# Attention of a GNN + FFN kernel: the softmax denominators' products laid over four column quarters of TensorE

### What does this kernel compute?

```python
def _attention(x, Wqkv, Wproj):
    B, T, D = x.shape                                    # 1, 1250, 768
    qkv = (x @ Wqkv).reshape(B, T, 3, H, HD)             # H = 12, HD = 64
    q, k, v = (qkv[:, :, 0], qkv[:, :, 1], qkv[:, :, 2])
    scores = jnp.einsum('bqhd,bkhd->bhqk', q, k) * jnp.float32(HD) ** (-0.5)
    attn = jax.nn.softmax(scores, axis=-1)
    out = jnp.einsum('bhqk,bkhd->bqhd', attn, v).reshape(B, T, D)
    return out @ Wproj
```

### What does the change do?

The two bits of `p` (hi, lo) times the two heads are four products with ones per slot. Each now has 32 output columns, in a quarter of the array of its own, and writes a quarter of `DEN`: quarters 0 and 1 hold the sums over `p_hi` of the two heads, quarters 2 and 3 those over `p_lo`. Once per block DVE adds the lower 64 partitions of the copy to the upper 64, takes the reciprocal on 64 partitions, and multiplies `value` in four instructions of 32 partitions each. `inverse` and `value` shrink from 512 to 418 columns, and `both` (64 partitions) is new.

```diff
+    QUARTER = P // 4
+        both = sb("both", [2 * QUARTER, WIDE], F32)
+        halves_added = sem("halves_added")
 ...
+        def add_halves(dve, nb):
+            w = BLOCKS[nb % len(BLOCKS)][1]
+            dve.wait_ge(den_copied, nb + 1)
+            if nb >= 1:
+                dve.wait_ge(value_ready, nb)
+            dve.tensor_tensor(both[:, 0:w], inverse[0:2 * QUARTER, 0:w], inverse[2 * QUARTER:P, 0:w], ALU.add
+                              ).then_inc(halves_added, 1)
 ...
         def finish_value(dve, nb):
             w = BLOCKS[nb % len(BLOCKS)][1]
-            dve.wait_ge(den_copied, nb + 1)
-            dve.reciprocal(inverse[:, 0:w], inverse[:, 0:w]).then_inc(inverse_ready, 1)
+            add_halves(dve, nb)
+            dve.wait_ge(halves_added, nb + 1)
+            dve.reciprocal(both[:, 0:w], both[:, 0:w]).then_inc(inverse_ready, 1)
             dve.wait_ge(inverse_ready, nb + 1)
             dve.wait_ge(acc_copied, nb + 1)
-            dve.tensor_tensor(value[:, nb % 2, 0:w], value[:, nb % 2, 0:w], inverse[:, 0:w], ALU.mult
-                              ).then_inc(value_ready, 1)
+            for q in range(4):
+                place = value[q * QUARTER:(q + 1) * QUARTER, nb % 2, 0:w]
+                ins = dve.tensor_tensor(place, place, both[(q // 2) * QUARTER:(q // 2 + 1) * QUARTER, 0:w], ALU.mult)
+            ins.then_inc(value_ready, 1)
 ...
-                for p, first in ((p_hi, True), (p_lo, False)):
+                for part, p in enumerate((p_hi, p_lo)):
                     for hd in range(2):
-                        dims = slice(hd * HD, (hd + 1) * HD)
-                        ins = pe.matmul(DEN[dims, 0:w], s.ones16[0:r, 0:HD], p[0:r, n % RING, hd, 0:w],
-                                        start=(first and k == 0), stop=(not first and k == NT - 1))
+                        quarter = slice((2 * part + hd) * QUARTER, (2 * part + hd + 1) * QUARTER)
+                        ins = pe.matmul(DEN[quarter, 0:w], s.ones16[0:r, 0:QUARTER], p[0:r, n % RING, hd, 0:w],
+                                        start=(k == 0), stop=(k == NT - 1),
+                                        tile_position=(0, (2 * part + hd) * QUARTER))
```

More of the change, by code:

```diff
@@ L1817, in attend @@
         p_lo = sb("p_lo", [P, RING, 2, 512], F16)
-        inverse = sb("inverse", [P, 512], F32)
-        value = sb("value", [P, 2, 512], F32)
+        inverse = sb("inverse", [P, WIDE], F32)
+        both = sb("both", [2 * QUARTER, WIDE], F32)
+        value = sb("value", [P, 2, WIDE], F32)
         warm = sb("warm", [P, 1], F32)
```

### What does the profiler show before the change?

How to read it: one execution, slowest core, us unless ns; L and a number is a source line. 1 busy time by engine, 2 the same in 40 slices (tenths; PEclk the granted TensorE clock), 3 DMA queues, 4 the chain that set the end, 5 groups by cost and what they waited for, 6 DMA issues and landing times. The chain is left out here.

```text
span 2189.2 us, 31569 instructions
## 1 busy us (share of the span) xinstructions
PE 1761.3 (80%) x11538; PEld 986.8 (45%) x11539; DVE 1304.8 (60%) x2268; ACT 1113.9 (51%) x2007; POOL 646.0 (30%) x725
## 2 busy tenths in 40 slices
PE   4899952999997899579649898989899974348992
PEld 2455421555554466345325444445454442325661
DVE  8577557877774311386356768676857545636324
ACT  4888143877773200364414666666666912435430
POOL 6696000533341000042201424242424502420003
PEclk9799955999999899589779999999999987569996
DMA  3011000011001611031240000000000012178436
GB/s 120 34 39 40 1 0 22 12 34 34 32 32 62 209 40 34 1 107 44 95 134 23 23 1 23 1 22 1 8 1 1 1 44 80 45 270 284 156 110 232
DMA packets 78568, 134.26 MB, mean 61 GB/s; under 512 B 10598, under 2 KB 49766, under 8 KB 78416
## 3 DMA queue, kind: packets, MB, share of 16 engines
q1 hardware_dynamic: 72432, 105.84, 14.3%
q0 software_dynamic: 5984, 26.39, 3.6%
HBM read 85.37 MB, written 46.83 MB: 60 GB/s over the span
## 5 line engine op out<-in xcount | busy, mean ns | idle before, releaser
L1947 POOL TENSOR_TENSOR a_p_lo<-a_work,a_p_hi 128x416 f16<-128x416 f32 (+3 forms) x220 | 216.7, 1009 | 437.4 <-ACT a_p_hi L2013 437.4
L1140 POOL TENSOR_TENSOR x<-g_work,g_p_hi 128x416 f16<-128x416 f32 (+1 forms) x120 | 122.3, 1039 | 336.1 <-ACT g_p_hi L1134 335.3
L2059 DVE TENSOR_REDUCE a_maxima<-bank 128x1 f32<-128x418 f32 (+3 forms) x360 | 196.0, 586 | 28.4 <-PE bank L2148 25.5
L2004 ACT ACTIVATE a_work<-bank 128x416 f32<-128x416 f32 (+2 forms) x360 | 165.8, 513 | 51.6 <-PE bank L2170 50.6
L390 POOL TENSOR_SCALAR h_hi<-e_iota,e_table 125x128 f16<-125x128 f16 x240 | 157.6, 675 | 46.0 <-PE bank L590 26.3
L2013 ACT ACTIVATE a_p_hi<-a_work 128x832 f16<-128x832 f32 (+2 forms) x180 | 161.6, 898 | 5.2
L74 PE MATMUL bank<-g_p_hi,h_hi 128*128 128x416 f16 (+1 forms) x480 | 163.6, 341 | 0.0
L76 PE MATMUL bank<-g_p_hi,h_lo 128*128 128x416 f16 (+1 forms) x480 | 163.1, 340 | 0.0
L75 PE MATMUL bank<-x,h_hi 128*128 128x416 f16 (+1 forms) x480 | 163.1, 340 | 0.0
L2148 PE MATMUL bank<-a_k,a_q 128*128 128x418 f16 (+3 forms) x360 | 110.8, 354 | 54.8 <-DVE a_k L2047 27.4
L409 ACT ACTIVATE h_lo<-e_iota,e_table 125x241 f16<-125x241 f16 x320 | 126.9, 488 | 18.9 <-DVE e_table L468 18.9
(11 more groups left out here) (355 smaller groups left out, 4743.3 us busy)
## 6 DMA issues: line engine op xcount, KB each, us to landing
x_w<-in_L_ffn_W SPq DMA_DIRECT2D x48, 384.0 KB, 4.1
slot_rows<-a_stack SPq DMA_DIRECT2D x2, 5184.0 KB, 23.7
x_row<-slot_rows SPq DMA_DIRECT2D x27, 384.0 KB, 3.9
slot_out<-x_y SPq DMA_DIRECT2D x27, 384.0 KB, 2.4
x<-in_x SPq DMA_DIRECT2D x2, 3456.0 KB
qkv_w<-in_L_ffn_Wqkv SPq DMA_DIRECT2D x18, 384.0 KB, 3.4
p_w<-in_L_gnn_W SPq DMA_DIRECT2D x4, 1536.0 KB, 6.8
w<-in_L_gnn_W SPq DMA_DIRECT2D x16, 384.0 KB, 5.7
```

The source lines that it names most:

```text
L1947: ins = pool.tensor_tensor(p_lo[0:r, n % RING, hd, 0:w], work[0:r, n % RING, hd, 0:w], p_hi[0:r, n % RING, hd, 0:w], ALU.subtract)
L2004: ins = act.activation(work[0:r, n % RING, hd, 0:w], s.ps[2 * (n % 2) + hd][0:r, 0:w], ACT.Exp, scale=scale)
L2059: ins = dve.tensor_reduce(maxima[0:rows(t), hd * NT + t, g:g + 1], bank[0:rows(t), 0:w], AX.X, ALU.max)
```

### How fast was the old version?

| | before |
|---|---|
| time, median of 3 | 2188.51 us |
| the profiled execution's own time | 2190.95 us |
| its span in the trace | 2189.2 us |
| PE busy | 1761.3 us, 80% |
| DVE busy | 1304.8 us, 60% |
| ACT busy | 1113.9 us, 51% |
| POOL busy | 646.0 us, 30% |
| mean granted TensorE clock | 0.891 |
| attention slots, first to last value product | 1182.2 to 1754.1 us |

### What was expected?

PE was taken as the bound of the attention slots most of the time, DVE close behind. Terms: -27 + 22 + 3.5 + 2 = about +0.5 us, giving 2189 us, range 2179 to 2208.

### What happened to the run time?

Change in run time: +3.0%.

The changed kernel takes 2257.37 us, the median of 4 runs (2254.56 to 2258.84), against 2189.06 us for the kernel before on the same chips: a ratio of 1.0305, 95% interval 1.0289 to 1.0321. It is 68 us slower; the forecast was 2189 us, with 2179 to 2208 us as its range.

The account below looks back on a forecast made before the run.

Parts of the forecast that it names:

- the change of the slots at -1.5 us: Attention slots: 27 us saved on PE, less 22 us and 3.5 us taken back through DVE.
- a saving of 27 us: PE in 180 slots: one pass of 0.18 us less, 32 us, with only 1 of the last pair's 5 us counted.
- 25.5 us that DVE takes back: Slots: 22 us behind second and third blocks' finishes, plus 3.5 us of saving not gained where DVE is the bound.
- a draw: Whole kernel: about +0.5 us, no change that counts; chance of a time within 0.2%: 0.36.
- one pass of 0.18 us goes in every slot: Denominator products: four quarters run side by side as the halves do, saving 0.18 us x 180 slots = 32 us.
- 3.5 us off for slots in which DVE is the bound: Near the third block's finish: about four slots of 0.18 us in each of five pairs are not gained.
- DVE's finish gets 2.2 us longer: Once per block: three more multiplies and an addition lengthen DVE's finish of 2.74 + 0.59 us by about 2.2 us.
- in the second and third block the added time goes straight to PE, 22 us: Finish stands ahead of the maxima, PE already waits 0.80 and 2.42 us: 2 x 5 pairs x 2.2 = 22 us.
- in the first it is hidden: The first block's finish falls beside the long q and k products, so its added DVE time costs nothing.
- the last pair, where nothing runs beside the slots, gains 1 us: Last pair: ACT, 73 busy us of 85, is nearly as full as PE; 1 of its 5 us saving counted.
- the strongest way to a loss is four quarters that do not overlap better than two: Quarter products: nothing saved, DVE still costs 24 us, about 2212 us; slower by over 0.2% overall: 0.37.

Follow-up runs that it names:

- the quarters alone: Changed kernel with the block's finish of before and all four quarter products reading p_hi: 2185.63 us against 2191.39 us for the kernel before, ratio 0.9976.

### Why was the prediction wrong?

The main cause of the 68 us is the longer work of DVE at the end of each block: an addition and three more multiplies ahead of the row maxima for which PE waits. (The work runs in 180 slots, each a tile of keys against a block of queries; a block is finished at tile 3 of the next, and a finish is named here by the block in which it is done.) With the products of before and only DVE's new finish the kernel took 2253.85 us; with the new products and DVE's old finish it took 2185.63 us, against 2191.39 us before. Both have the smaller buffers of the change, so these do not cost either. The slots of the changed kernel are 59.8 us longer. Set against the kernel with the quarters alone, which has the same work on PE, the three parts can be read from PE's busy and idle time in the slots:

- the quarters: PE busy 534.5 to 522.8 us, so 11.7 us less;
- PE's idle time: 38.0 to 87.9 us, so 49.8 us more, 47 of them waits for DVE;
- the slower clock: the same products keep PE busy 544.5 us in place of 522.8, so 21.7 us more.

Together they make the 59.8 us. The last block's finish, which nothing covers, is 2.5 us longer (from the last product to the end of DVE's last subtraction 7.7 us for 5.2). The two profiled executions lie 63.6 us apart, and the medians 68.3; what is left beyond these 62.3 us was not traced to a cause.

The forecast put the change of the slots at -1.5 us: a saving of 27 us, and 25.5 us that DVE takes back. So it missed by 61 us, in three terms. The saving was 11.7 us and not 27 (15 us of the miss), PE's idle time grew by 49.8 us and not 25.5 (24 us), and the slower clock, which the sum put at nothing, took 21.7 us (22 us). The two steps that turned a draw into a clear loss are the last two: the price of DVE's finish, and the clock.

Point by point:

- **That one pass of 0.18 us goes in every slot, 32 us in all, of which 27 stay.** The pass does go: the four quarters start within 0.01 us of each other. But the step into the 32-column products is 0.27 us where products of one shape follow in 0.18, and the step out to the scores is no shorter than it was from the 64-column ones (0.28 us for 0.27). The gain is 0.065 us per slot, 11.7 us of PE's busy time in all, and even of this 6.5 us came back as idle time: with the quarters alone the slots were 5.2 us shorter. The forecast took 3.5 us off for slots in which DVE is the bound; this is the only measurement that bears on it. The Trainium skill, page "TensorEngine Tiling (Array Packing)", section "Key Properties", says that changing the tiling mode, unlike changing the tile, drains the engine. The trace agrees: the steps between 128, 64 and 32 columns take 0.27 to 0.29 us at full clock, those within a shape mostly 0.18 us.
- **That DVE's finish gets 2.2 us longer, since fewer partitions do not shorten an instruction.** The reason was right (0.58 us for 32 partitions, 0.59 for 128), the size was not. DVE's work in the slots grew from 395.0 to 454.75 us, which is 3.3 us per block. I took the price of a multiply from rows in which it always ran alone: all 18 took 0.59 us. Beside POOL's subtraction the same kind of instruction takes 1.27 us, and 10 of the 18 additions and 16 of the 72 multiplies ran so. Of the 59.75 us about 18 are this: additions 17.4 us for 18 x 0.59 = 10.6, multiplies 52.9 us for 72 x 0.583 = 42.0. The trace of the kernel before already had the second price, in another instruction of DVE with two inputs in SBUF, the subtraction of each block: half of the 18 took 0.90 to 1.31 us. By line, with min/median/max in ns:

```profile
L1911 DVE TENSOR_TENSOR heads_lo<-a_value,heads_hi x18: 585/746/1306, 1239.6 to 1759.4; 128x416 f16<-128x416 f32 x12, 128x418 f16<-128x418 f32 x6
```

- **That in the second and third block the added time goes straight to PE, 22 us, and in the first it is hidden.** This was the right mechanism. In the second block DVE's finish grew by 1.28 + 3.74 - 0.59 = 4.43 us, and PE's wait right behind it from 0.43 to 5.20 us, while a later one of 0.80 us went. In the third it grew by 1.26 + 2.38 - 0.59 = 3.05 us, and PE's wait from 2.42 to 5.79 us. In the first block PE has no new wait. With 2.2 in place of 3 to 4.4 us the term was too small.
- **That the last pair, where nothing runs beside the slots, gains 1 us.** It lost: PE waits there three times 2.9 us for a subtraction of DVE that now stands behind the longer finish. These 8.7 us were in no term.
- **The clock was missing from the sum.** The trace of the kernel before gave the sign: of its five waits of 2.42 us, three had the clock at 0.50 behind them, 10.2 us in all, and two had it at 1.00. In the changed one it falls to 0.50 in each of the ten waits of 5.2 and 5.8 us, and the products behind them start 0.34 us apart for 0.18; with the last pair that is 78.5 us at half. With 22 extra products for PE in each of those ten waits, and all other instructions the same, the clock stayed at 0.99 and the kernel took 2234.32 us for 2257.37, so 23 us were the clock's. The Trainium skill, page "TensorE: Matmul & The Clock Gate", section "HAM oscillation — how this bites in real kernels", tells of a kernel that goes cold again at every wait of its loop, and puts the cost at half of the throttled time. Here the cost was less than that: the kernel with the extra products was at half clock for 6.8 us of its slots, 71.7 us less than the changed one. Half of that is 36, and the slots differ by 20. Part of the time at half clock lay inside the waits, where PE had nothing to do.
- **That the strongest way to a loss is four quarters that do not overlap better than two.** They overlapped. The loss came from the term that I had, but undersized, and from the one that I did not have.

Nor did it help to cut DVE's finish into three pieces with the jobs between them: 2256.41 us, the longest wait 3.2 us instead of 5.8, and PE idle nearly as long in total (83.4 us for 87.9). And with the addition kept but the three extra multiplies taken out the kernel took 2205.01 us. In steps of 17.4 and 41.0 us of DVE's work the slots grew by 20.1 and 44.9 us: in these stretches DVE is the bound, and a microsecond of it costs one and a little. With the clock kept up it cost 0.8 (44.6 us of slots for 56.6 of DVE), so most of the rest is the clock.

### What carries over to other kernels?

Work moved from the bound engine to one that is "only 70% busy" has to be priced in the stretch where it lands: here DVE was full exactly where it got the work, and 12 us saved on PE were bought with 60 us on DVE. Splitting one instruction on 128 partitions into four on 32 costs three more whole instructions, and here an instruction with two inputs in SBUF had a second price beside a busy POOL, up to double: look at whether the rows from which you take a price ever met that neighbour. Last, when a wait of PE grows, ask what the clock does behind it; a column width of its own for a few products also costs at its edges, so a pass saved is not a pass gained.

### What did the runs show of the hardware?

- **Changing the column width of the products.** Start to start mostly 0.18 us for products of 416 moving columns within one shape (128 or 64 columns wide), 0.27 to 0.29 us where the width changes to or from 128, 64 or 32. Four products of 128 x 32 in the four quarters start within 0.01 us, and the next product 0.28 us after them.
- **VectorE and GpSimd.** An f32 addition or multiply of DVE with both inputs in SBUF took 0.58 to 0.59 us with POOL idle and 1.25 to 1.29 us while POOL was in a subtraction; POOL's pair of subtractions took 2.38 us for 1.91 beside it. The reciprocal, with one input, took 2.75 us in either case (2.74 to 2.76 over all 18). The Trainium skill, page "SBUF — State Buffer", section "🔬 SBUF: two separate sides", speaks of a port pair that a DVE instruction with two SBUF inputs and a GpSimd instruction lock for each other, the later one blocking fully. The trace agrees. Here are four instructions in a row of the changed kernel that meet so, from the timelines of DVE and POOL:

```profile
1456.35 0.58 DVE L1919 TENSOR_TENSOR a_value<-a_value,a_both 32x418 f32<-32x418 f32 x1
...
1456.67 1.10 POOL L1962 TENSOR_TENSOR a_p_lo<-a_work,a_p_hi 128x416 f16<-128x416 f32 x1 [4.19 <-ACT a_p_hi L2028]
...
1456.95 1.27 DVE L1919 TENSOR_TENSOR a_value<-a_value,a_both 32x418 f32<-32x418 f32 x1
...
1457.73 1.32 POOL L1962 TENSOR_TENSOR a_p_lo<-a_work,a_p_hi 128x416 f16<-128x416 f32 x1
```

Each of the last three ends a fixed time after the end of the one above it on the other engine, whenever it began itself: POOL's 0.83 to 0.84 us after DVE's, DVE's 0.44 to 0.45 us after POOL's. This holds for all 26 slow additions and multiplies of this kernel, and the DVE instruction that is already under way when POOL's begins keeps its 0.58 us. So the later one waits for the end of the earlier. No run took POOL's work away. Here is the view by line, over the multiplies of two finishes of the changed kernel, with POOL beside the last two of the four and then without it (ns, min/median/max):

```profile
L1919 DVE TENSOR_TENSOR a_value<-a_value,a_both x4: 582/926/1268, 1455.8 to 1458.2; 32x418 f32<-32x418 f32 x4
...
L1919 DVE TENSOR_TENSOR a_value<-a_value,a_both x4: 581/583/586, 1492.5 to 1494.3; 32x416 f32<-32x416 f32 x4
```

- **The clock.** It fell from 1.00 to 0.50 in all waits of PE of 5.2 and 5.8 us. With the addition kept but the three extra multiplies taken out, it fell at each of the five waits of 3.90 us and behind one of 1.93 us; with DVE's finish cut into three pieces, in stretches with waits of no more than 3.2 us; before the change, behind three of the five waits of 2.42 us. With full work on PE in place of the ten long waits, and waits of 1.2 and 1.8 us left, it stood in the first five pairs.
